# A post-norm attention layer with a quantized linear: the query projections' PSUM bank shared with the scores by a plan, and another order of blocks

**Profile.** How to read it: one execution, slowest core, us unless ns; L and a number is a source line. 1 busy time by engine, 2 the same in 40 slices (tenths; PEclk the granted TensorE clock), 3 DMA queues, 4 the chain that set the end, 5 groups by cost and what they waited for, 6 DMA issues and landing times.

```text
span 352.7 us, 6236 instructions; the slowest of 8 cores (349.3 to 352.7 us)
## 1 busy us (share of the span) xinstructions
PE 326.5 (93%) x2128; PEld 221.2 (63%) x2128; DVE 265.4 (75%) x789; ACT 188.2 (53%) x475; POOL 79.4 (23%) x114
## 2 busy tenths in 40 slices
PE   0599998999999999999999999999999999999992
PEld 0467756645635765765855445477378888888881
DVE  2429799998999898889999949398148957754184
ACT  3426300497894777786787979853553532221000
POOL 0000050030150120930372608730120013220000
PEclk9999999999899699999999999999999999999998
DMA  6999791506165544286482482514041463200022
GB/s 144 310 335 256 220 171 20 180 2 93 60 90 137 166 72 112 72 168 187 92 129 90 137 142 59 155 54 137 15 180 59 167 193 115 63 3 0 0 121 119
DMA packets 16696, 42.55 MB, mean 121 GB/s; under 512 B 3940, under 2 KB 4324, under 8 KB 16664
## 3 DMA queue, kind: packets, MB, share of 16 engines
q1 hardware_dynamic: 16328, 41.74, 44.9%
q0 software_dynamic: 336, 0.41, 1.0%
HBM read 29.32 MB, written 6.35 MB: 101 GB/s over the span
## 4 chain that ended last, share of the span: by engine, by line
PE 72%; issue 10%; DVE 6%; DMA 6%; ACT 4%; SPq 1%; DVEq 0%
PE ps L836 13%; PE ps L780 12%; PE ps L692 10%; PE ps L749 9%; PE ps L762 8%; PE ps L765 8%; PE ps L724 5%; PE ps L678 3%; DMA probs<-x_own 2%; DVE unused L1028 2%; ACT probs L875 2%; DMA qs<-xo 2%; PE ps L813 2%; DMA w_raw<-wq 2%; DVE mx L1028 1%
## 5 line engine op out<-in xcount | busy, mean ns | idle before, releaser
L1028 DVE CUSTOM_DVE_ANT_0 unused<-ps,distance 128x256 bf16<-128x256 f32 (+2 forms) x192 | 104.1, 597 | 11.1 <-PE ps L724 10.4
L875 ACT ACTIVATE probs<-ps 128x512 f32<-128x512 f32 (+7 forms) x256 | 91.0, 419 | 28.6 <-PE ps L749 24.9
L749 PE MATMUL ps<-qs,ks 116*128 116x512 f32 (+4 forms) x176 | 73.5, 429 | 3.4 <-ACT probs L875 2.3
L724 PE MATMUL ps<-ks,qs 96*128 96x256 f32 (+2 forms) x192 | 71.4, 394 | 2.2 <-DVE mxf L1028 0.8
L692 PE MATMUL ps<-xw,wqs 128*128 128x512 f32 x192 | 52.5, 409 | 12.8 <-DVE xw L1003 12.8
L749 PEld LDWEIGHTS ps<-qs,ks 116*128 116x128 f32 x176 | 34.0, 196 | 33.9 <-ACT probs L875 28.8
L692 PEld LDWEIGHTS ps<-xw,wqs 128*128 128x128 f32 x192 | 37.4, 199 | 19.7 <-DVE xw L1003 12.8
L724 PEld LDWEIGHTS ps<-ks,qs 96*128 96x128 f32 x192 | 37.8, 200 | 15.3 <-DVE mx L1028 6.0
L1251 POOL TENSOR_SCALAR_AFFINE_SELECT probs<-probs 128x256 f32<-128x256 f32 x64 | 26.8, 429 | 90.4 <-ACT probs L875 89.9
L762 PE MATMUL ps<-probs,v 128*32 128x64 f32 (+7 forms) x512 | 43.3, 409 | 0.1
L765 PE MATMUL ps<-probs,ones 128*32 128x64 f32 (+7 forms) x512 | 42.4, 406 | 0.0
(11 more groups left out here) (122 smaller groups left out, 405.1 us busy)
## 6 DMA issues: line engine op xcount, KB each, us to landing
wst<-wf SPq DMA_DIRECT2D x13, 512.0 KB, 6.4
qs<-xo SPq DMA_DIRECT2D x18, 256.0 KB, 5.6
w_raw<-wq SPq DMA_DIRECT2D x8, 512.0 KB, 5.9
wf_d<-wst SPq DMA_DIRECT2D x8, 512.0 KB, 5.4
w_raw<-wo SPq DMA_DIRECT2D x8, 512.0 KB, 4.2
w_raw<-wf_d SPq DMA_DIRECT2D x8, 512.0 KB, 3.9
probs<-x_own SPq DMA_DIRECT2D x4, 512.0 KB, 10.2
probs<-x_other SPq DMA_DIRECT2D x4, 512.0 KB, 14.5
```

Source lines behind the costliest of these rows:

```text
L724: nc.tensor.matmul(mx_ps[use_of(g, m) % MXB][:, 0:keys], qs[0:3 * D, g % 2, h, q * P:(q + 1) * P], ks[0:3 * D, k0:k0 + keys], start=True, ...
L749: nc.tensor.matmul(o, ks[0:KR, n * P:(n + 1) * P], qs[0:KR, t % 2, h:h + heads, STEP * n:TQ], start=True, stop=True).then_inc(sc_done, 1)
L875: nc.scalar.activation(prob(n)[:, h, :], sc_ps[(t * SC + i) % SCB][:, at_col:at_col + N], ACT.Exp, scale=SLOPE[t * HPG + h]).then_inc(exp_ ...
L1028: nc.vector.tensor_tensor_reduce(out=unused[:, m % 2, 0:keys], in0=mx_ps[use % MXB][:, 0:keys], in1=distance[:, d0:d0 + keys], scale=1.0, ...
```

**Starting point.**

| | us |
|---|---|
| time, median of 3 runs | 354.26 (353.23 to 355.7) |
| profiled execution, its own time | 354.4 |
| profiled span, slowest core (6) | 352.7 |
| TensorE busy (matmul) | 326.5 (93%) |
| VectorE busy | 265.4 (75%) |
| ScalarE busy | 188.2 (53%) |
| GpSimd busy | 79.4 (23%) |
| chain that ended last: TensorE, issue, VectorE, DMA, ScalarE | 72%, 10%, 6%, 6%, 4% |

**Task.**

```python
x = hidden_states                       # [4, 1024, 1024] fp32
qkv = x @ Wqkv                          # 32 query heads of 32, one key head, one value head
scores = q @ k^T * d**-0.5 + slope[h] * (pos_k - pos_q), causal
attn = softmax(scores) @ v              # then @ Wo
x = layernorm(x + attn @ Wo)
w_q = round(w / scale).clip(-8, 7) * scale   # scale = absmax / 7 for each group of 128
x = layernorm(x + x @ w_q^T + bias)
```

**Modification.** Bank 0, which held the projections of groups 0, 2, 4, 5, 6, 7, becomes a third bank for the scores. `SHARED_BY` lists for each projection (and for the output projection) the stretch of scores, as (group, score), in which the bank is not open to scores. `plan_score_banks` walks through all scores in order, gives each the open bank whose last use is oldest, and notes what it has to wait for: the exponentials of that bank's last score, or the read-out of a projection. A projection waits for the exponentials of the last score that used the bank. The transposition of the maxima of group 0 waits for the identity itself. Every entry of `TIMES`, on all five engines, gets another value.

```diff
-MXB, SCB = 3, 2
+MXB = 3
+
+SHARED_BY = {4: ((0, 0), (1, 3)), 5: ((2, 13), (3, 4)), 6: ((3, 8), (4, 4)), 7: ((4, 8), (5, 4)), "out": ((NG - 1, 0), (NG, 0))}
+SCORE_BANK, SCORE_AFTER, PROJECT_AFTER = [], [], {}
+
+def plan_score_banks():
+    last_use, asked = {0: None, 1: None, 2: None}, [None, None, None]
+    owner = {}
+    for use in range(NG * SC):
+        here = divmod(use, SC)
+        taken = [who for who, (begin, end) in SHARED_BY.items() if begin <= here < end]
+        if taken and taken[0] not in PROJECT_AFTER:
+            PROJECT_AFTER[taken[0]] = last_use[2]
+            owner["shared"] = taken[0]
+        free = [b for b in (0, 1, 2) if not (b == 2 and taken)]
+        bank = min(free, key=lambda b: -1 if last_use[b] is None else last_use[b])
+        SCORE_BANK.append(bank)
+        if bank == 2 and "shared" in owner:
+            SCORE_AFTER.append(("project", owner.pop("shared")))
+        else:
+            SCORE_AFTER.append(None if last_use[bank] is None else ("score", last_use[bank]))
+        last_use[bank] = use
...
 # PE, order of the blocks: begin, stretch
         "project": {
-            0: (-25.578116, 0.104761), 1: (-12.426301, 0.078854), 2: (-1.525462, 0.172898), 3: (2.483369, 0.650505),
-            4: (14.964691, 0.701773), 5: (34.840364, 0.246506), 6: (52.28284, 0.467173), 7: (64.325685, 0.548806),
+            0: (-15.288211, 3.407647), 1: (10.320789, 0.054134), 2: (13.113055, 0.058598), 3: (13.278283, 1.091857),
+            4: (17.95978, 0.667472), 5: (35.947109, 0.161301), 6: (55.580693, 0.372193), 7: (63.98046, 0.568696),
         },
         "piece": {
-            0: (2.497953, 0.752034), 1: (15.085892, 1.222156), 2: (25.303312, 0.815859), 3: (34.332894, 0.719678),
-            4: (51.995612, 0.830615), 5: (64.028318, 0.91788), 6: (69.420468, 0.910315), 7: (85.271127, 0.701314),
+            0: (13.351755, 0.99058), 1: (18.08883, 1.057789), 2: (26.257966, 0.780505), 3: (33.327272, 0.874446),
+            4: (55.292923, 0.939235), 5: (63.657878, 0.895488), 6: (74.095182, 1.153079), 7: (85.783251, 0.78218),
         },
...
 # SP, the weight tiles' loads
         "load_w": {
-            0: (13.279411, 1.537647), 1: (16.10967, 0.057), 2: (16.695535, 0.069072), 3: (21.765847, 1.198982),
+            0: (10.62166, 0.069451), 1: (10.69768, 0.549989), 2: (24.254069, 0.614948), 3: (33.856094, 7.015159),
...
-        a_ps, mx_ps, sc_ps, out_ps, sum_ps = bank[0], bank[1:4], bank[4:6], bank[6], bank[7]
+        a_ps, mx_ps, sc_ps, out_ps, sum_ps = bank[0], bank[1:4], [bank[4], bank[5], bank[0]], bank[6], bank[7]
...
 # project(g, k), k == 0
+                    if PROJECT_AFTER.get(g) is not None:
+                        pe.wait_ge(exp_done, exps_of(PROJECT_AFTER[g]))
...
 # score(t, i)
-                if use >= SCB:
-                    bt, bi = divmod(use - SCB, SC)
-                    bn, bh = SCORES[bi]
-                    pe.wait_ge(exp_done, bt * EXPS + bn * HPG + bh + heads_at_once(bn))
-                o = sc_ps[use % SCB][:, 0:heads * N].rearrange("p (h q) -> p h q", h=heads)
+                if SCORE_AFTER[use]:
+                    kind, which = SCORE_AFTER[use]
+                    if kind == "score":
+                        pe.wait_ge(exp_done, exps_of(which))
+                    else:
+                        pe.wait_ge(q_lo, which + 1)
+                o = sc_ps[SCORE_BANK[use]][:, 0:heads * N].rearrange("p (h q) -> p h q", h=heads)
...
 # turn_maxima(g)
+                if g == 0:
+                    pe.wait_ge(ident_in, 16)
...
 # attended_first(0)
+                    pe.wait_ge(exp_done, exps_of(PROJECT_AFTER["out"]))
```

More of the change, by code:

```diff
@@ L93, with exps_of @@
 WHOLE = [q for q in range(QB) if SPLIT * P * (q + 1) <= CH]
-MXB, SCB = 3, 2
+MXB = 3
[18 more added lines that the diff above has]
+        last_use[bank] = use
+def exps_of(use):
+    t, i = divmod(use, SC)
+    n, h = SCORES[i]
+    return t * EXPS + n * HPG + h + heads_at_once(n)
+plan_score_banks()
 SCALE_STEPS = 13
@@ L182 @@
     "SP": {
[L183 to L188, removed]
+        "load_wkv": {None: (-8.155262, 0.041512)},
@@ L189 @@
+        "load_qscale": {None: (12.069245, 3.227719)},
+        "load_ident": {None: (26.833538, 0.314277)},
+        "load_distance": {None: (24.473754, 0.283761)},
+        "load_own": {0: (-0.165354, 2.298318), 1: (0.131954, 0.02), 2: (0.329628, 0.284901), 3: (9.730966, 1.22546)},
+        "load_other": {0: (15.693704, 0.086349), 1: (17.605929, 0.608625), 2: (20.343693, 2.191949), 3: (21.222184, 6.785585)},
         "load_wq": {
-            0: (-24.341837, 0.214037), 1: (-2.568794, 0.321913), 2: (7.272257, 0.328293), 3: (17.249925, 0.029865),
@@ L191 @@
-            4: (21.857635, 0.037539), 5: (32.371437, 0.192743), 6: (55.81367, 0.299426), 7: (61.549728, 0.051168),
+            0: (-11.337654, 0.020642), 1: (12.10535, 0.024892), 2: (18.129644, 0.062273), 3: (21.878829, 2.675897),
+            4: (28.565758, 1.272793), 5: (48.080328, 0.083716), 6: (54.174518, 0.761856), 7: (62.737009, 5.57439),
         },
         "put_queries": {
-            0: (20.535265, 0.029344), 1: (24.233976, 8), 2: (53.052839, 3.954853), 3: (57.784819, 1.381323),
-            4: (78.121425, 0.434327), 5: (96.901398, 8), 6: (108.149084, 8), 7: (129.497514, 0.158028),
+            0: (22.209138, 0.029943), 1: (36.239966, 0.042338), 2: (48.268423, 0.02), 3: (61.401327, 0.029921), 4: (74.021801, 8),
@@ L196 @@
+            5: (89.084805, 5.405477), 6: (107.134269, 2.597728), 7: (133.498884, 0.202127),
         },
         "put_maxima": {
-            0: (30.718887, 0.044787), 1: (48.021354, 8), 2: (61.378693, 0.063153), 3: (81.981643, 6.349702),
-            4: (97.362902, 0.039588), 5: (108.201296, 0.950602), 6: (130.410883, 1.278733), 7: (142.24663, 0.075362),
+            0: (39.68589, 5.137423), 1: (50.697479, 1.56334), 2: (61.816353, 0.310042), 3: (74.3259, 0.198879),
+            4: (89.820571, 0.232397), 5: (112.248649, 2.526177), 6: (137.00652, 0.361962), 7: (159.98545, 4.156987),
@@ L217 @@
-            4: (127.991335, 0.022064), 5: (136.91129, 0.042976), 6: (147.514529, 6.328853),
+            0: (58.437387, 0.657971), 1: (72.762434, 0.033285), 2: (84.249519, 0.230129), 3: (105.726222, 0.967022),
+            4: (129.555624, 1.016819), 5: (139.780204, 0.152809), 6: (169.972168, 0.210909),
         },
         "put_reciprocals": {
-            0: (56.068536, 0.095834), 1: (91.137065, 2.275038), 2: (103.144772, 0.744171), 3: (112.531213, 0.040254),
-            4: (132.384052, 0.35642), 5: (137.219796, 0.829913), 6: (148.409859, 0.14239),
+            0: (67.73337, 0.026943), 1: (74.36336, 0.862061), 2: (97.04685, 0.292815), 3: (121.950302, 1.971427),
@@ L229 @@
+            4: (142.345833, 1.070167), 5: (159.671993, 4.686222), 6: (179.914959, 0.523752),
+        },
+        "load_bias": {None: (173.457376, 0.036093)},
+        "load_rows": {0: (181.261216, 0.669373), 1: (182.125941, 0.335235), 2: (183.818064, 5.704259), 3: (183.928275, 6.650856)},
         "load_back": {
-            0: (147.388381, 0.030809), 1: (149.535718, 0.136567), 2: (158.425632, 6.640543), 3: (159.734021, 1.537215),
-            4: (167.714059, 0.020831), 5: (173.562977, 3.782065), 6: (174.174975, 1.545206), 7: (174.360981, 0.240313),
+            0: (167.783833, 2.511748), 1: (181.278894, 0.321491), 2: (183.11405, 0.684548), 3: (185.952381, 0.351912),
+            4: (192.713735, 0.423564), 5: (197.05272, 8), 6: (202.648969, 0.044964), 7: (203.817631, 0.030558),
@@ L257 @@
-        "turn_values": {None: (4.257038, 0.041692)},
-        "attended_first": {0: (91.27868, 0.169831), 1: (91.384856, 1.897042), 2: (91.474366, 6.16091), 3: (92.625932, 0.044954)},
+            0: (25.134153, 0.237566), 1: (27.081536, 2.291851), 2: (51.692819, 4.694799), 3: (62.137705, 1.126985),
+            4: (69.65551, 0.052696), 5: (78.102696, 7.568913), 6: (88.099195, 2.629237), 7: (91.301375, 0.732478),
+        },
+        "turn_values": {None: (23.189159, 0.682924)},
+        "attended_first": {0: (90.650874, 2.647142), 1: (90.7509, 0.060537), 2: (90.855441, 4.592511), 3: (98.362828, 0.020733)},
@@ L259 @@
         "attended": {
-            0: (93.93323, 0.066249), 1: (99.076188, 0.444792), 2: (102.116765, 4.835266), 3: (105.350892, 0.109387),
-            4: (107.87673, 0.025216), 5: (109.028914, 6.921248), 6: (118.720483, 4.390353), 7: (121.486152, 0.144397),
+            0: (101.948058, 8), 1: (102.639118, 0.931488), 2: (105.12786, 0.27942), 3: (106.41197, 0.290912),
+            4: (109.080387, 7.047579), 5: (117.616137, 0.307992), 6: (135.456346, 6.004056), 7: (141.335821, 1.501989),
         },
@@ L263 @@
         "turn_weights": {
-            0: (107.660732, 0.063338), 1: (108.770015, 0.09219), 2: (113.512083, 0.665284), 3: (119.544959, 0.629405),
-            4: (122.247246, 0.053706), 5: (132.019432, 0.436069), 6: (136.024756, 0.270964), 7: (139.608527, 0.032541),
```

(99 more changed lines are left out.)

83 lines of the change are left out of this document (30 added, 53 removed), and 14 rows, old and new, of the table TIMES.

**Forecast.** VectorE and TensorE, nearly full from 60 to 210 us, were taken as the bound, so only waits could be saved: 354.3 - 3 (third bank 2, VectorE 1) + 1.5 for new waits, about 352.8 us, range 346 to 360.

**Effect.** Run time stayed within half a per cent, up by 0.38%.

| | before | after |
|---|---|---|
| time, median of 20 runs each, us | 355.25 | 355.85 |
| ratio to before, 95% interval | | 1.0038 (1.002 to 1.0055) |
| profiled execution, its own time / slowest span | 354.4 / 352.7 | 355.2 / 353.5 |
| VectorE's wait for pieces, us | 10.4 | 6.9 |
| TensorE busy 60 to 210 us / 210 to 240 us (core 6) | 145.8 / 29.5 | 143.9 / 26.3 |

A forecast was written before the change was run, and what follows sets the result against it.

The forecast's parts named there:

- the 1% on either side: Whole kernel: a time within 1% of the kernel before, chance 0.37; faster by over 1% 0.36, slower by over 1% 0.27.
- What bounds the kernel from 60 to 210 us: From 60 to 210 us VectorE and TensorE are nearly full and no work is removed, so only waiting can be saved.
- The third bank gives 2 us: Scores running three deep ahead of ScalarE shorten TensorE's 2.3 us idle behind the exponentials; taken as 2 us saved.
- 1 us at VectorE: Scores ahead of ScalarE hold up fewer pieces, so VectorE's 10.4 us of waits for pieces shrink by perhaps 1 us.
- The 28.8 us in which a weight load waited for the exponentials: TensorE's weight loads waited 28.8 us for the exponentials, taken as hidden under matmuls.
- The new order costs about 1.5 us: New waits at projection 5, VectorE's maxima between quantization steps, and the start's weight tiles and later keys: 1.5 us together.
- the net of bank and order, put at 1.5 us: Whole kernel: 3 us saved in waits against 1.5 us of new waits, from 354.3 to about 352.8 us.
- What is saved there comes out at the end: Waits saved where the third bank acts, 60 to 210 us, were taken off the kernel's time: 3 us from 354.3.
- the strongest way to slower: TensorE runs projection 5's 24 matmuls and group 2's values without a piece; VectorE runs dry some 3 us, later again: 360 us.
- The two early weight tiles cost no wait at the start: First 45 us: two weight tiles load ahead of x_other, key projection's second half comes nine matmuls later; no wait expected there.

**Why the prediction was wrong.**

The forecast was 352.8 us, 0.4% faster; measured was 355.85 us, 0.38% slower (ratio 1.0038, 1.002 to 1.0055). That is inside the range of 346 to 360 us and inside the 1% on either side that had the largest chance, but on the other side. The main cause is that the changed kernel gained a lead of 5.5 us by 217 us and spent it on a chain of reciprocal loads and normalizations that came no sooner: 3.75 us of idle time on the slowest core, and 2.7 us more in the blocks behind it, most of it for a lowered clock. Point by point:

- **What bounds the kernel from 60 to 210 us: VectorE and TensorE are both nearly full, so only waits can be saved.** The runs bear this out, and waits were saved: TensorE's idle time behind the exponentials fell from 2.3 to 1.0 us, VectorE's wait for the pieces from 10.4 to 6.9 us.
- **The third bank gives 2 us, read from TensorE's idle time behind the exponentials, and 1 us at VectorE.** The source of the first term was too narrow. The 28.8 us in which a weight load waited for the exponentials were called hidden; they fell to 15.4 us, and the busy time of the same 176 score matmuls, which counts a wait of an issued matmul, fell from 73.5 to 67.1 us on the slowest core (in part by the clock). And a bank's worth depends on the order of blocks. With the bank alone, in the old order, the kernel took 355.57 us, ratio 1.0009 (0.9985 to 1.0032): nothing at the slowest core, 1.4 us in the mean of all cores. In the new order it is worth more: without the third bank that order took 358.88 and 360.96 us in two undisturbed runs, with it 355.85. The worth of bank and order together can't be made from the two taken apart.
- **The new order costs about 1.5 us** (projection 5 in one piece, later keys, new waits). Alone it cost about 4.6 us, by those two runs, and together with the bank it brought TensorE to the end of group 7's pieces and group 6's scores 5.5 us sooner on the slowest core (217.5 against 223.0 us). So the net of bank and order, put at 1.5 us, was mis-sized at that place.
- **What is saved there comes out at the end.** This is the step that failed. It was a sum of savings without a look at who else has to be ready at that place. The normalizations of groups 3, 4 and 5 on GpSimd hang on three loads in series through one buffer, the first issued behind the maxima of group 6. In the changed kernel the values of group 6 stood idle 3.75 us behind the normalization of group 4 (1.2 to 3.75 us over the eight cores). With the cuts moved ahead of that normalization the kernel took 357.55 us: the wait went over to the output projection, which needs the normalization of group 5. With the first two loads issued earlier it took 351.48 us, ratio 0.9938 (0.9914 to 0.9962). So about 1% was lost at this chain (1.0038 less 0.9938, 3.6 us; each ratio is to its own runs of the kernel before, as the two kernels were not measured side by side).
- **VectorE runs dry and that makes 360 us, the strongest way to slower.** It did not come: VectorE waited less for pieces than before. TensorE waited once for VectorE's maxima at about 90 us, 2.2 to 2.3 us on four of the eight cores, and the lead came all the same.
- **The two early weight tiles cost no wait at the start.** The first values began at 78.2 us against 77.1 (median of the cores), about 1 us later; what of it is due to the tiles wasn't tried.

Why the result is slightly slower and not equal: the granted clock. The kernel before had 1.00 on all eight cores from 205 to 265 us. In the changed kernel six cores had 0.89 or 0.94 from 205 to 235 us and four 0.94 from 235 to 265 us. Core 5 and core 1 of the changed kernel, each with both stretches:

```profile
205.00:235.00 30.00, 28.70 (x217) 19.03 (x216) 20.49 (x61) 20.46 (x55) 17.30 (x20) 1.00 0.36 110
235.00:265.00 30.00, 29.25 (x217) 18.77 (x216) 20.33 (x58) 16.14 (x47) 7.63 (x8) 1.00 0.27 94
```

```profile
205.00:235.00 30.00, 28.16 (x208) 17.28 (x208) 18.33 (x53) 18.89 (x51) 16.87 (x20) 0.94 0.29 91
235.00:265.00 30.00, 29.26 (x206) 17.78 (x205) 19.81 (x59) 14.04 (x43) 7.49 (x8) 0.94 0.30 97
```

Core 5 idled 1.3 us ahead of the values of group 6, kept its clock and ended at 346.0 us; core 1 idled 1.8 us and ended at 349.3; core 6 idled 3.75 us and ended last, at 353.5. What the clock costs can be read by comparing cores over the same blocks (us, from the traces of one execution each):

| | values of group 6 to values of group 7 | values of group 7 to the end of the output projection |
|---|---|---|
| before, clock 1.00, eight cores | 25.4 | 46.8 |
| after, clock 1.00 in the stretch | 25.8 (two cores) | 46.8 (four cores) |
| after, clock 0.94 | 27.4 (four cores) | 48.4 to 48.5 (four cores) |
| after, clock 0.89 | 28.1 and 28.6 (two cores) | |

So a mean clock of 0.94 instead of 1.00 over a stretch cost 1.6 us in either column, and 0.89 cost 2.3 to 2.8 us. On core 6 the account closes: its values of group 6 began at 221.2 us, 2.0 us sooner than in the kernel before; those of group 7 at 249.3 us, 0.7 us later; and it ended at 353.5 against 352.7 us. With the first two loads issued earlier there was no idle time over 0.4 us at this place, all eight cores kept 1.00 from 205 to 235 us, and the first of the two columns is 25.8 to 25.9 us. So the lowered clock of this stretch goes with the wait and is part of the 1%. The Trainium skill, "TensorE: Matmul & The Clock Gate", section "HAM oscillation — how this bites in real kernels", tells of the same pattern, work that starts slow behind a wait for data; the trace agrees, with 1.94 us instead of 1.07 for eight matmuls behind the wait.

**What to carry to other kernels.**

Before a saving in a pipelined stage is added to the end, look at the next place where the bound engine meets another engine, and ask at what time that engine's chain is ready, and on what it hangs: here a chain of three load and normalize steps was ready only 2.4 us ahead of TensorE. No wait of TensorE in the profile of before showed it, but one of GpSimd did, 10.5 us for the reciprocals of group 3. The wait of an engine that is not the bottleneck costs nothing until the bottleneck comes sooner. A wait that vanishes when one block is moved ahead of it may only go over to the next consumer, so move the start of the chain, not its end. And a wait on a transfer belongs on a queue where nothing urgent stands behind it.

**What the runs showed of the hardware.**

- A load of reciprocals that reads what a store wrote costs more than its transfer: where the load stood right behind its store, SyncE issued the store at 181.40 us and could issue the load at 184.66 us, as it waited for the first to land. That held up the two loads behind it, ScalarE waited 3.9 us for one of them, and the lead was gone (values of group 6 at 221.8 us, 221.6 in the kernel before). The Trainium skill, "DMA: Bandwidth & Descriptors", section "Two DMAs through the same engine are not ordered", says why this wait can't be left out: only the completion semaphore orders a read behind the write.
- One link of the chain, from the issue of the load to the start of the normalization, took 6.6 us (203.69 to 210.27) and 7.9 us (211.63 to 219.52) for 256 KB.
- Even with no idle time over 0.4 us from 196 to 245 us (the kernel with early reciprocals, 351.48 us), six of its cores had 0.94 as granted clock from 235 to 265 us, where the kernel before had 1.00. It cost them 1.6 us each: 48.4 to 48.5 us from the values of group 7 to the end of the output projection, 46.8 on the two others. In this stretch the chain of its slowest core passes three times through an exponential of 0.50 to 0.55 us between single scores (two times in the kernel before). But core 5 of the changed kernel passes three such exponentials too and kept 1.00. What lowers the clock here wasn't tried.
